# Attention's softmax scaling moved from VectorE to GpSimd, with GpSimd's program written out head by head

## The chip, the core and the metric

The kernel runs on one core of a Trainium2 chip. The metric is device time in microseconds (us) of the whole program, two layers of a small network. Engines are called by these names: PE is TensorE, DVE is VectorE, ACT is ScalarE, POOL is GpSimd, SP is SyncE, which here issues DMAs only. Each engine runs its own program in order; they meet through semaphores: one instruction raises a count when it is done, another waits for a count.

## The reference, cut to what matters

```python
q = (x @ wq).reshape(B, S, H, hd)            # B 2, S 512, H 16 heads, hd 128
k = x @ wk; v = x @ wv                       # one key and value head for all
scores = einsum('bthd,btkd->bhtk', q, k_sel) * hd ** -0.5   # 32 keys per row
p = softmax(scores, axis=-1)
o = einsum('bhtk,btkd->bthd', p, v_sel)
x = x + o.reshape(B, S, H * hd) @ wo + ffn(xn)              # ffn: experts, top 2
```

The layer ahead of this attention picks the keys; the expert block (`ffn`) runs just before the attention stage, and its rows are fetched and added to the residual during it. The second layer (a state-space scan and a gated MLP) comes after.

## The kernel before

The program is a row of blocks with a barrier between them. The block in question is attention. It goes through 32 heads, 16 of the first batch row and 16 of the second, h = 0 to 31. Of each head there are four row tiles j of 128 queries; since attention is causal and the keys are masked by `index`, tile j has (j+1)*128 columns: 128, 256, 384 and 512.

Each matmul operand in full precision is kept as a high and a low part, so one product is three matmuls (`matmul3`, lines 57 to 59), and each operand needs a copy (the high part) and a subtraction (the low part).

A head goes through these steps: PE projects queries (`project`, weights `wq_h`, `wq_l`); ACT copies the high part (`query`, line 1176), DVE subtracts (line 1226); PE makes scores (`score`); DVE adds the mask and takes the row's extreme (`masked`, line 1234); ACT takes the exponential and the row sum (`exponential`, line 1187); DVE takes the reciprocal of the sum (line 1241) and multiplies the tile by it (line 1243, both in `normalise`); PE turns the tile by transposes (`turn`, line 1118); ACT copies (line 1180) and DVE subtracts (line 1248, `turned`); PE multiplies with the values (`weigh`); ACT and DVE split the result (`weighed`, lines 1193 and 1256); PE multiplies with `wo` (`output`), adding up in PSUM over the 16 heads of a batch row.

The order on each engine is written by hand in a function `step(h, ...)`, which mixes head h with its neighbours. PE does in step h: turn(h,0), project(h+1), turn(h,1), weigh(h-1), score(h+1,0), turn(h,2), score(h+1,1), turn(h,3), output(h-1), score(h+1,2), score(h+1,3). So turn(h,0) opens a head on PE and its project follows at once. Between the batch rows (step 16) PE waits for DVE to add the finished output to the residual (line 1296), and clears the output banks (line 1093).

POOL has the side work, for two heads at a time (`split`): it splits `wq` and `wo` of coming heads into high and low part (line 64 and lines 439, 1026), and one piece of the next layer's weights (`f_raw` into `fw_h`, `fw_l`, lines 1044 and 1046). During the first eight heads it also issues 16 indirect DMAs that fetch the expert rows (`y_pick`, line 1066), and in heads 8 to 23 it weighs them, adds the two picks and adds them to the residual (lines 1073, 1075, 1077). None of these waits for the head in hand, except that a buffer must be free.

Of the kernel before, what the change touches and what calls it, by code (L numbers as in the profile page):

```python
# [66 lines left out]
def two_layers(nc, x, wq_idx, wk_idx, w_iw, wq, wk, wv, wo, w_router, e_weights,  # L67
# [32 lines left out]
    with ExitStack() as top:  # L100
        def sem(name):
            return top.enter_context(nc.semaphore(name))
# [817 lines left out]
        with ExitStack() as c:  # L920
# [19 lines left out]
            FP = 3 * KD * FI // (NB * H // 2)  # L940
            f_raw = s("f_raw", [P, FP])
# [7 lines left out]
            raw_free = sem("a_raw_free")  # L949
# [43 lines left out]
            with nc.Block() as block:  # L993
                @block.sync
                def _(sp):
# [10 lines left out]
                    for b in range(NB):  # L1006
                        with sp.Fori(0 if b else 1, H // 2) as i:
                            for u in range(2):
                                sp.wait_ge(raw_free, b * H + 2 * i + u - 1)
                                load_q(sp, i, u)  # L1010
                                load_o(i, u)
                            sp.wait_ge(f_split, i + b * (H // 2))
                            load_piece(i + b * (H // 2))

                @block.gpsimd
                def _(pool):
                    pool.memset(zero[:, :], 0.0).then_inc(s_zero, 1)

                    def split_o(i, u):

                        pool.wait_ge(o_in[u], 16 * (i + 1))
                        pool.wait_ge(wo_used, 2 * i + (u + 1))
                        pool.sem_inc(stand, 1)
                        split_hi(pool, wo_h[:, u, :], wo_raw[:, u, :]).then_inc(wo_hi, 1)
                        pool.wait_ge(wo_hi, 2 * i + (u + 1))
                        pool.tensor_tensor(wo_l[:, u, :], wo_raw[:, u, :],
                                           wo_h[:, u, :].bitcast(F32), ALU.subtract).then_inc(wo_ready, 1)
                        pool.wait_ge(wq_ready, 2 * i + (u + 1))
                        pool.wait_ge(wo_ready, 2 * i + (u + 1))
                        pool.sem_inc(raw_free, 1)  # L1030

                    def split(i, more=True):


                        if not isinstance(i, int) or i > 0:
                            split_q(pool, i, 1)
                        split_o(i, 0)
                        if more:
                            split_q(pool, i + 1, 0)
                        split_o(i, 1)  # L1040

                        pool.wait_ge(f_in, 16 * (i + 1))
                        piece = bass.ds(i * FP, FP)
                        pool.tensor_copy(fw_h[:, piece], f_raw[:, :]).then_inc(f_hi, 1)
                        pool.wait_ge(f_hi, i + 1)
                        pool.tensor_tensor(fw_l[:, piece], f_raw[:, :], fw_h[:, piece].bitcast(F32),
                                           ALU.subtract).then_inc(f_split, 1)

                    n = [0]

                    def then(ins):
                        n[0] += 1
                        ins.then_inc(y_sum, 1)
                        pool.wait_ge(y_sum, n[0])

                    FETCH = 4
# [3 lines left out]
                    for i in range(FETCH):  # L1062
                        split(i)
                        for j in range(i * NT // FETCH, (i + 1) * NT // FETCH):
                            for m in range(PICKS):
                                pool.indirect_dma_start(
                                    y_pick[m][:, j, :], None, y_dram,
                                    bass.IndirectOffsetOnAxis(slot[:, j, m:m + 1], 0)).then_inc(y_in, 16)
                    for j in range(NT):
                        split(FETCH + j)  # L1070
                        pool.wait_ge(y_in, 16 * NT * PICKS)
                        for m in range(PICKS):
                            then(pool.tensor_scalar(y_pick[m][:, j, :], y_pick[m][:, j, :],
                                                    rw[:, j, m:m + 1], 1.0, ALU.mult, ALU.mult))
                        then(pool.tensor_tensor(y_pick[0][:, j, :], y_pick[0][:, j, :],
                                                y_pick[1][:, j, :], ALU.add))
                        then(pool.tensor_tensor(acc[:, j, :], acc[:, j, :], y_pick[0][:, j, :],
                                                ALU.add))
                    assert n[0] == Y_STEPS * NT
                    with pool.Fori(FETCH + NT, NB * H // 2 - 1) as i:  # L1080
                        split(i)
                    split(NB * H // 2 - 1, more=False)
# [135 lines left out]
                def _(dve):  # L1218
# [40 lines left out]
                    def step(h, u, before, now, after):  # L1259
# [619 lines left out]
```

## Time and profile before

| what | value |
|---|---|
| median of 3 runs | 851.78 us (845.38 to 853.24) |
| profiled execution, first to last instruction | 849.6 us |
| PE busy | 679.9 us, 80% of the span |
| DVE busy | 682.9 us, 80% |
| ACT busy | 402.7 us, 47% |
| POOL busy | 373.1 us, 44% |
| DVE line 1243 (the multiplication that is moved), 128 instructions | 64.3 us busy |

The span is that of one profiled execution. The median lies 2.2 us above it, which is what lies around the span in a run. Busy shares are means over stages that are bound by different engines; attention fills the stretch from about 300 to 566 us.

### The profile page before, as it was taken

The numbers are of one execution on the slowest core, as the hardware profiler recorded it, in microseconds if no ns is written. First come the engines' busy times: TensorE is split into PE (matmuls) and PEld (weight loads), VectorE is DVE, ScalarE is ACT, GpSimd is POOL, SyncE is SP. The second block draws the span as 40 slices with busy tenths as digits, with TensorE's granted clock in tenths as the row PEclk, the third lists the DMA queues.
The fourth block names the chain that finished last, engine by engine and source line by source line (L and its number), as shares of the span: only waits on it lengthen the run. The fifth ranks groups of instructions, "written<-read, shape, count | busy, mean of one in ns | idle before, by whom it ended". The sixth has DMA issues, their size and how long they took to land. (4 is left out here: it accounts for less than half of the span.)

```text
span 849.6 us, 13662 instructions
## 1 busy us (share of the span) xinstructions
PE 679.9 (80%) x3598; PEld 547.5 (64%) x3599; DVE 682.9 (80%) x1421; ACT 402.7 (47%) x883; POOL 373.1 (44%) x408
## 2 busy tenths in 40 slices
PE   4899997999999889999989999976554575457434
PEld 3788885565555578888878888864343464356324
DVE  6489987455455378998978898887899999999996
ACT  2376665222222156666646656644852553455240
POOL 5111463001001155565563444315266786767574
PEclk9999998999999999999999999996776876687667
DMA  6344361111111122221111111100111100110001
GB/s 224 105 163 144 135 236 36 31 38 50 37 37 44 42 66 71 62 77 47 34 56 35 46 34 56 34 9 18 41 52 47 50 25 25 49 47 27 25 0 50
DMA packets 36912, 51.13 MB, mean 60 GB/s; under 512 B 4608, under 2 KB 32064, under 8 KB 35856
## 3 DMA queue, kind: packets, MB, share of 16 engines
q1 hardware_dynamic: 34288, 43.67, 15.8%
q0 software_dynamic: 2592, 7.08, 2.4%
q8 instruction: 15, 0.25, 0.1%
q14 instruction: 17, 0.14, 0.1%
HBM read 41.49 MB, written 9.24 MB: 60 GB/s over the span
## 5 line engine op out<-in xcount | busy, mean ns | idle before, releaser
L1187 ACT ACTIVATE sc<-sc,nmax 128x128 f32<-128x128 f32 (+3 forms) x128 | 71.5, 559 | 47.2 <-DVE nmax L1234 47.1
L804 PE MATMUL ps<-ew,xT 128*128 x184 | 86.9, 616 | 4.5 <-issue 2.5
L1472 POOL TENSOR_TENSOR dbx<-xdt,index 128x2048 f32<-128x2048 f32 x15 | 71.5, 4767 | 34.3 <-PE ps L1569 33.1
L1487 POOL TENSOR_TENSOR acc<-acc,hc 128x512 f32<-128x512 f32 x16 | 69.0, 4314 | 39.1 <-DVE acc L1780 29.3
L1722 DVE TENSOR_TENSOR_SCAN dbx<-da,dbx 128x2048 f32<-128x2048 f32 x16 | 76.1, 4759 | 0.2 <-DVE dbx L1815 0.2
L768 POOL DMA_DIRECT2D y_scratch<-e_y x22 | 12.0, 546 | 134.0 <-DVE e_y L866 134.0
L64 POOL TENSOR_SCALAR wq_h<-wq_raw 128x256 fp32r<-128x256 f32 x48 | 19.8, 412 | 109.9 <-PE ps L59 62.6
L1243 DVE TENSOR_SCALAR sc<-sc,rrec 128x128 f32<-128x128 f32 (+3 forms) x128 | 64.3, 502 | 4.5
L1547 PE MATMUL ps<-ident,f_hid 128*128 128x128 f32 x64 | 15.7, 427 | 63.8 <-DVE f_hid L1772 57.0
L1234 DVE CUSTOM_DVE_ANT_0 sc<-ps,index 128x128 f32<-128x128 f32 (+3 forms) x128 | 62.0, 485 | 5.1 <-PE ps L59 1.3
L1248 DVE TENSOR_TENSOR pT_l<-ps,pT_h 128x128 fp32r<-128x128 f32 (+3 forms) x128 | 62.0, 485 | 3.2 <-ACT pT_h L1180 0.6
L1180 ACT ACTIVATE pT_h<-ps 128x128 fp32r<-128x128 f32 (+3 forms) x128 | 55.1, 431 | 19.2 <-PE ps L1118 16.6
L591 DVE SCALAR_TENSOR_TENSOR index<-irelu,small,index 128x128 f32<-128x128 f32 (+3 forms) x128 | 63.4, 554 | 0.8 <-ACT irelu L567 0.2
L804 PEld LDWEIGHTS ps<-ew,xT 128*128 128x128 f32 x184 | 33.8, 194 | 44.1 <-issue 44.1
L57 PE MATMUL ps<-xnT_h,wq_h 128*128 128x512 f32 x128 | 54.8, 428 | 5.4 <-DVEq L1219 1.7
L859 DVE TENSOR_TENSOR e_hid<-e_gate,ps 128x512 f32<-128x512 f32 x23 | 15.8, 687 | 53.4 <-ACT e_gate L842 53.4
L1569 PE MATMUL ps<-ident,dbx 128*128 128x128 f32 x256 | 36.2, 295 | 28.1 <-DVE acc L1734 19.9
L1118 PE MATMUL ps<-ident,sc 128*128 128x128 f32 x320 | 57.3, 277 | 0.9 <-DVE pT_l L1248 0.4
L567 ACT ACTIVATE irelu<-ps 128x128 f32<-128x128 f32 (+3 forms) x128 | 51.9, 437 | 11.1 <-PE ps L59 6.5
L1547 PEld LDWEIGHTS ps<-ident,f_hid 128*128 128x128 f32 x64 | 12.6, 223 | 66.9 <-DVE f_hid L1772 59.8
L1569 PEld LDWEIGHTS ps<-ident,dbx 128*128 128x128 f32 x256 | 32.1, 154 | 32.0 <-DVE dbx L1722 17.2
L58 PE MATMUL ps<-xnT_l,wq_h 128*128 128x512 f32 x128 | 51.8, 405 | 0.0
(238 smaller groups left out, 2229.4 us busy)
## 6 DMA issues: line engine op xcount, KB each, us to landing
ew<-in_L_experts SPq DMA_DIRECT2D x8, 1536.0 KB
index<-b_scratch SPq DMA_DIRECT2D x16, 512.0 KB, 3.7
wq_raw<-in_L_attn_wq SPq DMA_DIRECT2D x32, 128.0 KB, 2.2
wo_raw<-in_L_attn_wo SPq DMA_DIRECT2D x32, 128.0 KB, 2.0
f_raw<-in_L_mlp SPq DMA_DIRECT2D x16, 192.0 KB, 2.4
slots_scratch<-zero_row SPq DMA_DIRECT2D x1, 2944.0 KB, 11.0
xg<-slots_scratch SPq DMA_DIRECT2D x23, 128.0 KB, 2.0
y_scratch<-e_y POOLq DMA_DIRECT2D x22, 128.0 KB, 2.1
```

The source lines that it names most:

```text
L591: dve.scalar_tensor_tensor(index[:, j, 0:width(j)], relu[:, j % NR, 0:width(j)], small[:, j, bass.ds(h, 1)], index[:, j, 0:width(j)], ALU. ...
L804: last = pe.matmul(ps[:, bank, :], xT[:, u, k, :], ewf[:, bass.ds(e * WE + (at + k * HE), HE)], start=k == 0, stop=k == KD - 1)
L1118: last = pe.transpose(ps[:, PT0 + j % 2, n * P:(n + 1) * P], pr[:, u, j, n * P:(n + 1) * P], ident[:, :])
L1180: act.activation(pT_h[:, u, 0:j + 1, j * P:(j + 1) * P], ps[:, PT0 + j % 2, 0:width(j)].rearrange("p (c t) -> p c t", t=P), ACT.Copy).then ...
L1187: act.activation(pr[:, u, j, 0:width(j)], sc[:, u, j, 0:width(j)], ACT.Exp, bias=nmax[:, u, j:j + 1], scale=-1.0, accum_out=rowsum[:, u, j ...
L1234: dve.tensor_tensor_reduce(sc[:, u, j, 0:width(j)], ps[:, S0 + j % 2, 0:width(j)], index[:, b * TB + j, 0:width(j)], -SCALE, 3e38, ALU.add ...
L1243: dve.tensor_scalar(pr[:, u, j, 0:width(j)], pr[:, u, j, 0:width(j)], rrec[:, u, j:j + 1], None, ALU.mult).then_inc(pr_ready, 1)
L1248: dve.tensor_tensor(pT_l[:, u, 0:j + 1, j * P:(j + 1) * P], ps[:, PT0 + j % 2, 0:width(j)].rearrange("p (c t) -> p c t", t=P), pT_h[:, u, ...
L1472: pool.tensor_tensor(dbx[:, u, :, :], xdt[:, :, :], bcast[:, u:u + 1, :].broadcast_to([P, CH, TOK]), ALU.mult).then_inc(dbx_ready[u], 1)
L1487: pool.tensor_tensor(acc[:, VT:, :], acc[:, VT:, :], hc[:, u, :, :], ALU.add).then_inc(y_pool, 1)
L1569: last = pe.transpose(ps[:, ST + g, (2 * m + k) * P:(2 * m + k + 1) * P], dbx[:, u, k, (2 * g + m) * P:(2 * g + m + 1) * P], ident[:, :])
L1722: dve.tensor_tensor_scan(h, da[:, u, :, :, :].rearrange("p k b t -> p (k b t)"), h, 0.0, ALU.mult, ALU.add).then_inc(s_scan, 1)
```

## The change

DVE keeps the reciprocal (`invert`), POOL does the multiplication (`normalise`, line 1035 of the changed kernel) on the same tiles. POOL's program of this block, which was a run of two-head pieces and a loop, becomes one list of 32 heads without a loop: per head the multiplication of tile 3, the split of `wo`, the split of `wq` for the head after next, one share of side work (`extra`), and the multiplications of tiles 0 to 2 of the next head. SP's loads are issued in a matching order, each behind the split that frees its buffer. PE and ACT keep their order. Lines from about 941 on shift by 1 to 18: the transposes of line 1118 are at 1136 in the changed kernel, DVE's 1226, 1234, 1241, 1248 and 1256 at 1244, 1252, 1259, 1263 and 1271.

```diff
-                    for b in range(NB):
-                        with sp.Fori(0 if b else 1, H // 2) as i:
-                            for u in range(2):
-                                sp.wait_ge(raw_free, b * H + 2 * i + u - 1)
-                                load_q(sp, i, u)
-                                load_o(i, u)
-                            sp.wait_ge(f_split, i + b * (H // 2))
-                            load_piece(i + b * (H // 2))
+                    for h in range(2, NB * H + 2):
+                        if h < NB * H:
+                            sp.wait_ge(wq_ready, h - 1)
+                            load_q(sp, h % H // 2, h % 2)
+                        if 3 <= h < NB * H + 1:
+                            sp.wait_ge(wo_ready, h - 2)
+                            load_o((h - 1) % H // 2, (h - 1) % 2)
+                        if h % 2 == 1:
+                            n = h // 2
+                            if n < PIECES:
+                                sp.wait_ge(f_split, n)
+                                load_piece(n)
...
-                    def split(i, more=True):
-                        if not isinstance(i, int) or i > 0:
-                            split_q(pool, i, 1)
-                        split_o(i, 0)
-                        if more:
-                            split_q(pool, i + 1, 0)
-                        split_o(i, 1)
...
+                    def split_o(h):
+                        u = h % 2
+                        pool.wait_ge(o_in[u], 16 * (h // 2 + 1))
+                        pool.wait_ge(wo_used, h + 1)
                         split_hi(pool, wo_h[:, u, :], wo_raw[:, u, :]).then_inc(wo_hi, 1)
+                        pool.wait_ge(wo_hi, h + 1)
                         pool.tensor_tensor(wo_l[:, u, :], wo_raw[:, u, :],
                                            wo_h[:, u, :].bitcast(F32), ALU.subtract).then_inc(wo_ready, 1)
+                    def normalise(h, j):
+                        u = h % 2
+                        pool.wait_ge(r_ready, TB * h + j + 1)
+                        pool.tensor_scalar(pr[:, u, j, 0:width(j)], pr[:, u, j, 0:width(j)],
+                                           rrec[:, u, j:j + 1], 1.0, ALU.mult, ALU.mult)\
+                            .then_inc(pr_ready, 1)
+                    def piece_hi(i):
                         pool.wait_ge(f_in, 16 * (i + 1))
+                        pool.tensor_copy(fw_h[:, i * FP:(i + 1) * FP], f_raw[:, :]).then_inc(f_hi, 1)
+                    def piece_lo(i):
+                        hi = fw_h[:, i * FP:(i + 1) * FP]
                         pool.wait_ge(f_hi, i + 1)
+                        pool.tensor_tensor(fw_l[:, i * FP:(i + 1) * FP], f_raw[:, :], hi.bitcast(F32),
                                            ALU.subtract).then_inc(f_split, 1)
+                    def weighted(j):
+                        for m in range(PICKS):
+                            pool.tensor_scalar(y_pick[m][:, j, :], y_pick[m][:, j, :],
+                                               rw[:, j, m:m + 1], 1.0, ALU.mult, ALU.mult).then_inc(y_sum, 1)
+                    def combined(j):
+                        pool.wait_ge(y_sum, Y_STEPS * j + 2)
+                        pool.tensor_tensor(y_pick[0][:, j, :], y_pick[0][:, j, :],
+                                           y_pick[1][:, j, :], ALU.add).then_inc(y_sum, 1)
+                        pool.wait_ge(y_sum, Y_STEPS * j + 3)
+                        pool.tensor_tensor(acc[:, j, :], acc[:, j, :], y_pick[0][:, j, :],
+                                           ALU.add).then_inc(y_sum, 1)
+                    def extra(h):
+                        if h % 2 == 0 and h // 2 < PIECES:
+                            piece_hi(h // 2)
+                        elif h % 2 == 1 and h // 2 < PIECES:
+                            piece_lo(h // 2)
+                        if h < NT:
+                            for m in range(PICKS):
+                                pool.indirect_dma_start(
+                                    y_pick[m][:, h, :], None, y_dram,
+                                    bass.IndirectOffsetOnAxis(slot[:, h, m:m + 1], 0)).then_inc(y_in, 16)
+                        elif h < 2 * NT + TB:
+                            j, lower = divmod(h - NT, 2)
+                            if lower:
+                                combined(j)
+                            else:
+                                pool.wait_ge(y_in, 16 * NT * PICKS)
+                                weighted(j)
+                        elif h < 2 * NT + 2 * TB + TB:
+                            j, lower = divmod(h - NT, 2)
+                            if j < NT and lower:
+                                combined(j)
+                            elif j < NT:
+                                weighted(j)
                     for u in range(2):
                         pool.wait_ge(y_out[u], 16 * ((BLOCKS - u) // 2))
                     pool.wait_ge(y_last, 16)
+                    for j in range(3):
+                        normalise(0, j)
+                    for h in range(NB * H):
+                        normalise(h, 3)
+                        split_o(h)
+                        if h + 2 < NB * H:
+                            split_q(pool, (h + 2) // 2, (h + 2) % 2)
+                        extra(h)
+                        if h + 1 < NB * H:
+                            for j in range(3):
+                                normalise(h + 1, j)
...
-                    def normalise(h, u, j):
+                    def invert(h, u, j):
                         dve.wait_ge(exp_ready, TB * h + (j + 1))
                         dve.reciprocal(rrec[:, u, j:j + 1], rowsum[:, u, j:j + 1]).then_inc(r_ready, 1)
-                        dve.wait_ge(r_ready, TB * h + (j + 1))
-                        dve.tensor_scalar(pr[:, u, j, 0:width(j)], pr[:, u, j, 0:width(j)],
-                                          rrec[:, u, j:j + 1], None, ALU.mult).then_inc(pr_ready, 1)
                     def turned(h, u, j):
                         dve.wait_ge(pt_hi, TB * h + (j + 1))
@@ -1263,13 +1278,13 @@
                             norm_stats(dve, 0, norm2)
                         if now is not None:
-                            normalise(h, u, 2)
+                            invert(h, u, 2)
                         if after is not None:
                             query(h + 1, v)
                         if now is not None:
                             turned(h, u, 0)
                             turned(h, u, 1)
-                            normalise(h, u, 3)
+                            invert(h, u, 3)
                         if before is not None:
                             weighed(h - 1, v)
                         if after is not None:
@@ -1281,8 +1296,8 @@
                         if now is not None:
                             turned(h, u, 3)
                         if after is not None:
-                            normalise(h + 1, v, 0)
-                            normalise(h + 1, v, 1)
+                            invert(h + 1, v, 0)
+                            invert(h + 1, v, 1)
                             masked(h + 1, v, after, 2)
                             masked(h + 1, v, after, 3)
                         if last:
```

What it moves shows in the programs. Each row is one instruction: line, operation, what it writes and reads, size, and the semaphores it waits for. On POOL, in the heads in which the expert rows are added (`xn` and `y_pick` are the two picks), this stood before:

```order
L64 TENSOR_SCALAR wq_h<-wq_raw 128x256 [waits a_wq_ready,a_wo_ready,a_q_in0,a_q_ps]
L439 TENSOR_TENSOR wq_l<-wq_raw,wq_h 128x256 [waits a_wq_hi]
L64 TENSOR_SCALAR wo_h<-wo_raw 128x256 [waits a_o_in1,a_wo_used]
L1026 TENSOR_TENSOR wo_l<-wo_raw,wo_h 128x256 [waits a_wo_hi]
L1044 CAST fw_h<-f_raw 128x384 [waits a_wq_ready,a_wo_ready,f_in]
L1046 TENSOR_TENSOR fw_l<-f_raw,fw_h 128x384 [waits f_hi]
L1073 TENSOR_SCALAR xn<-xn,rw 128x256 [waits a_y_in]
L1073 TENSOR_SCALAR y_pick<-y_pick,rw 128x256 [waits a_y_sum]
L1075 TENSOR_TENSOR xn<-xn,y_pick 128x256 [waits a_y_sum]
L1077 TENSOR_TENSOR acc<-acc,xn 128x256 [waits a_y_sum]
```

The same place on POOL in the changed kernel, from tile 3 of an odd head to tile 3 of the next (`sc` is the tile of probabilities, `rrec` the reciprocals, `a_r` the semaphore that DVE raises with each of them):

```order
L1035 TENSOR_SCALAR sc<-sc,rrec 128x512 [waits a_r]
L64 TENSOR_SCALAR wo_h<-wo_raw 128x256 [waits a_wo_used,a_o_in1]
L1029 TENSOR_TENSOR wo_l<-wo_raw,wo_h 128x256 [waits a_wo_hi]
L64 TENSOR_SCALAR wq_h<-wq_raw 128x256 [waits a_q_in1,a_q_ps]
L439 TENSOR_TENSOR wq_l<-wq_raw,wq_h 128x256 [waits a_wq_hi]
L1046 TENSOR_TENSOR fw_l<-f_raw,fw_h 128x384 [waits f_hi]
L1056 TENSOR_TENSOR xn<-xn,y_pick 128x256 [waits a_y_sum]
L1059 TENSOR_TENSOR acc<-acc,xn 128x256 [waits a_y_sum]
L1035 TENSOR_SCALAR sc<-sc,rrec 128x128 [waits a_r]
L1035 TENSOR_SCALAR sc<-sc,rrec 128x256 [waits a_r]
L1035 TENSOR_SCALAR sc<-sc,rrec 128x384 [waits a_r]
L1035 TENSOR_SCALAR sc<-sc,rrec 128x512 [waits a_r]
```

Between the multiplication of tile 3 and that of tile 0 of the next head there now stand five to seven other instructions of the same queue. On DVE, the first half of a head before:

```order
L1241 RECIPROCAL rrec<-rowsum 128x1 [waits a_exp]
L1243 TENSOR_SCALAR sc<-sc,rrec 128x384 [waits a_r]
L1226 TENSOR_TENSOR qT_l<-ps,qT_h 128x512 [waits a_q_hi]
L1248 TENSOR_TENSOR pT_l<-ps,pT_h 128x128 [waits a_pt_hi]
L1248 TENSOR_TENSOR pT_l<-ps,pT_h 128x2x128 [waits a_pt_hi]
L1241 RECIPROCAL rrec<-rowsum 128x1 [waits a_exp]
L1243 TENSOR_SCALAR sc<-sc,rrec 128x512 [waits a_r]
```

And on DVE in the changed kernel:

```order
L1259 RECIPROCAL rrec<-rowsum 128x1 [waits a_exp]
L1244 TENSOR_TENSOR qT_l<-ps,qT_h 128x512 [waits a_q_hi]
L1263 TENSOR_TENSOR pT_l<-ps,pT_h 128x128 [waits a_pt_hi]
L1263 TENSOR_TENSOR pT_l<-ps,pT_h 128x2x128 [waits a_pt_hi]
L1259 RECIPROCAL rrec<-rowsum 128x1 [waits a_exp]
```

The multiplications are gone from DVE's queue; the reciprocal of tile 3 keeps its place behind the three subtractions.

## Rows read from the trace of the kernel before

**Rows 1.** 20 us inside attention: busy PE, PEld, DVE, ACT, POOL; then granted clock.

```profile
480.00:500.00 20.00, 19.91 (x138) 17.95 (x137) 18.41 (x57) 13.16 (x38) 11.85 (x19) 1.00 0.16 46
```

**Rows 2.** PE's order in time: the transposes that open heads 0, 16, 17, 18, 19, 31.

```profile
301.81 0.41 PE L1118 MATMUL ps<-ident,sc 128*128 128x128 f32 x1
...
431.23 0.27 PE L1118 MATMUL ps<-ident,sc 128*128 128x128 f32 x1
...
444.21 0.42 PE L1118 MATMUL ps<-ident,sc 128*128 128x128 f32 x1
...
453.27 0.27 PE L1118 MATMUL ps<-ident,sc 128*128 128x128 f32 x1
...
461.31 0.27 PE L1118 MATMUL ps<-ident,sc 128*128 128x128 f32 x1
...
557.78 0.49 PE L1118 MATMUL ps<-ident,sc 128*128 128x128 f32 x3
```

**Rows 3.** ACT's and DVE's order in time within head 18 (start, duration, instruction).

```profile
454.99 0.60 ACT L1176 ACTIVATE qT_h<-ps 128x512 fp32r<-128x512 f32 x1 [0.58 <-PE ps L59]
...
455.62 0.69 DVE L1226 TENSOR_TENSOR qT_l<-ps,qT_h 128x512 fp32r<-128x512 f32 x1 [0.72 <-ACT qT_h L1176]
456.23 0.79 DVE L1248 TENSOR_TENSOR pT_l<-ps,pT_h 128x128 fp32r<-128x128 f32 x2
456.94 0.15 DVE L1241 RECIPROCAL rrec<-rowsum 128x1 f32<-128x1 f32 x1
```

**Rows 4.** DVE's groups by shape in attention: busy us, mean ns.

```profile
L1243 DVE TENSOR_SCALAR sc<-sc,rrec 128x384 f32<-128x384 f32 x32 | 21.9, 684 | 1.1
...
L1243 DVE TENSOR_SCALAR sc<-sc,rrec 128x512 f32<-128x512 f32 x32 | 19.4, 605 | 1.1
...
L1243 DVE TENSOR_SCALAR sc<-sc,rrec 128x128 f32<-128x128 f32 x32 | 9.2, 288 | 1.1
```

**Rows 5.** POOL's groups by shape, whole program: busy us, mean ns, idle before.

```profile
L1026 POOL TENSOR_TENSOR wo_l<-wo_raw,wo_h 128x256 fp32r<-128x256 f32 x32 | 23.6, 738 | 2.7
...
L1046 POOL TENSOR_TENSOR fw_l<-f_raw,fw_h 128x384 fp32r<-128x384 f32 x13 | 13.2, 1012 | 1.0
L64 POOL TENSOR_SCALAR wo_h<-wo_raw 128x256 fp32r<-128x256 f32 x32 | 13.0, 406 | 71.5 <-issue 56.4 <-PE ps L59 12.9 <-DMA wo_raw<-in_L_attn_wo 2.2
...
L1066 POOL DMA_INDIRECT xn<-y_scratch,slot x8 | 8.0, 998 | 1.8 <-issue 1.5
...
L1044 POOL CAST fw_h<-f_raw 128x384 fp32r<-128x384 f32 x13 | 6.6, 506 | 2.1 <-issue 2.1
L1077 POOL TENSOR_TENSOR acc<-acc,xn 128x256 f32<-128x256 f32 x8 | 6.3, 793 | 0.6
...
L1073 POOL TENSOR_SCALAR xn<-xn,rw 128x256 f32<-128x256 f32 x8 | 4.6, 572 | 0.0
L1073 POOL TENSOR_SCALAR y_pick<-y_pick,rw 128x256 f32<-128x256 f32 x8 | 4.0, 494 | 0.8
...
L64 POOL TENSOR_SCALAR w_k_h<-w_k 128x512 fp32r<-128x512 f32 x1 | 0.6, 621 | 5.6 <-DMA w_k<-in_L_attn_wk 5.6
```

**Rows 6.** POOL's order in time, heads 0 and 1.

```profile
302.89 0.41 POOL L64 TENSOR_SCALAR wo_h<-wo_raw 128x256 fp32r<-128x256 f32 x1
303.38 0.73 POOL L1026 TENSOR_TENSOR wo_l<-wo_raw,wo_h 128x256 fp32r<-128x256 f32 x1
...
307.40 0.97 POOL L1066 DMA_INDIRECT y_pick<-y_scratch,slot  x1 [0.30 <-issue]
```

**Rows 7.** PE's order in time: two waits, with idle time and releaser in brackets.

```profile
305.55 0.33 PE L57 MATMUL ps<-kT_h,qT_h 128*128 128x128 f32 x1 [1.19 <-DVE qT_l L1226]
...
441.88 2.53 PE L1093 MATMUL ps<-zero,ident 128*128 128x512 f32 x4 [2.27 <-DVE acc L1296]
```

**Rows 8.** PE busy and granted clock in half microseconds behind those waits.

```profile
306.00:306.50 0.50, 0.50 (x6) 1.00 0.76 242
...
443.50:444.00 0.50, 0.50 (x2) 0.50 0.08 28
```

More of the change, by code:

```diff
@@ L940, in two_layers @@
             FP = 3 * KD * FI // (NB * H // 2)
+            PIECES = NB * H // 2
             f_raw = s("f_raw", [P, FP])
@@ L948, in two_layers @@
             o_in = [sem("a_o_in0"), sem("a_o_in1")]
-            raw_free = sem("a_raw_free")
             wo_hi = sem("a_wo_hi")
@@ L1017, in _ @@
                     pool.memset(zero[:, :], 0.0).then_inc(s_zero, 1)
[L1019 to L1023, printed above, removed]
+                    def split_o(h):
+                        u = h % 2
+                        pool.wait_ge(o_in[u], 16 * (h // 2 + 1))
+                        pool.wait_ge(wo_used, h + 1)
                         split_hi(pool, wo_h[:, u, :], wo_raw[:, u, :]).then_inc(wo_hi, 1)
-                        pool.wait_ge(wo_hi, 2 * i + (u + 1))
+                        pool.wait_ge(wo_hi, h + 1)
@@ L1026, in split_o @@
                         pool.tensor_tensor(wo_l[:, u, :], wo_raw[:, u, :],
                                            wo_h[:, u, :].bitcast(F32), ALU.subtract).then_inc(wo_ready, 1)
-                        pool.wait_ge(wq_ready, 2 * i + (u + 1))
-                        pool.wait_ge(wo_ready, 2 * i + (u + 1))
-                        pool.sem_inc(raw_free, 1)
-                    def split(i, more=True):
-                        if not isinstance(i, int) or i > 0:
-                            split_q(pool, i, 1)
-                        split_o(i, 0)
-                        if more:
-                            split_q(pool, i + 1, 0)
-                        split_o(i, 1)
+                    def normalise(h, j):
[4 more added lines that the diff above has]
+                            .then_inc(pr_ready, 1)
@@ L1042, in split @@
+                    def piece_hi(i):
                         pool.wait_ge(f_in, 16 * (i + 1))
-                        piece = bass.ds(i * FP, FP)
-                        pool.tensor_copy(fw_h[:, piece], f_raw[:, :]).then_inc(f_hi, 1)
+                        pool.tensor_copy(fw_h[:, i * FP:(i + 1) * FP], f_raw[:, :]).then_inc(f_hi, 1)
+                    def piece_lo(i):
+                        hi = fw_h[:, i * FP:(i + 1) * FP]
                         pool.wait_ge(f_hi, i + 1)
-                        pool.tensor_tensor(fw_l[:, piece], f_raw[:, :], fw_h[:, piece].bitcast(F32),
+                        pool.tensor_tensor(fw_l[:, i * FP:(i + 1) * FP], f_raw[:, :], hi.bitcast(F32),
@@ L1047, in split @@
                                            ALU.subtract).then_inc(f_split, 1)
[L1051 to L1058, printed above, removed]
+                    def weighted(j):
+                        for m in range(PICKS):
+                            pool.tensor_scalar(y_pick[m][:, j, :], y_pick[m][:, j, :],
+                                               rw[:, j, m:m + 1], 1.0, ALU.mult, ALU.mult).then_inc(y_sum, 1)
@@ L1061, in _ @@
                     pool.wait_ge(y_last, 16)
[L1062 to L1082, printed above, removed]
+                    for j in range(3):
[9 more added lines that the diff above has]
+                                normalise(h + 1, j)
                 @block.tensor
```

## The prediction

> **What bounds the kernel now.** I read the busy table by engine first, inside the stretch that the change touches. In 20 us of attention PE is busy for 19.91 us at the full clock, DVE for 18.41, POOL for 11.85 [rows 1]. So DVE is nearly full, POOL is not, and the stage goes at PE's pace. The order in time on PE says the same: turn(18,0) begins at 453.27 and turn(19,0) at 461.31, one head in 8.04 us [rows 2]. From the first head (301.81) to the last (557.78) it takes 255.97 us for 31 heads, 8.26 on average; the turn of the batch row alone (heads 16 to 17, 431.23 to 444.21) takes 12.98, and the head behind it 9.06 [rows 2]. Without these two, 29 heads take 233.9 us, 8.07 each. So there is next to nothing for a lighter DVE to free as long as PE is fed: even if every head came down from 8.07 to the 8.04 of head 18, that were 1 us, and if the residual at the batch turn came sooner, at most the 2.27 us that PE waits there [rows 7].
>
> What the reader must look for, then, is not how much work goes from DVE, but whether the multiplication still comes in time. I follow one head on ACT and DVE [rows 3], with T for the start of turn(h,0) (T = 453.27). ACT copies the projected queries at T+1.72, DVE subtracts at T+2.35 and then makes two subtractions of turned tiles from T+2.96; the reciprocal of tile 3 ends at 457.09, T+3.82, and the multiplication of tile 3 can follow. Every link of this chain is a matmul, a copy or a subtraction that the change leaves where it is, and DVE had been idle for 0.72 us just before it. A lighter DVE doesn't shorten it.
>
> **The change part by part.** DVE loses 128 multiplications, and its reciprocals stay. Of its time in attention that is about a fifth, but by the paragraph above it lies beside PE's work: worth 0 to 3 us, and I take 0.
>
> POOL gains them. What one costs there no row shows. The nearest rows are multiplications of other tiles on POOL: 256 columns by constants 0.406 us, 512 columns by constants 0.621, 256 columns by a number per row 0.572 and 0.494 [rows 5]. Constants give (0.621 - 0.406) / 256 = 0.84 ns a column, so 0.30 us for 128 columns and 0.62 for 512; a number per row adds 0.09 to 0.17. I take 0.40 for tile 0 and 0.72 for tile 3, nearest to the rows with a number per row; the bounds are 0.30 to 0.47 and 0.62 to 0.79. Between two instructions POOL leaves 0.08 us (0.41 long, but the next begins 0.49 later) [rows 6].
>
> The cost that decides is the order. POOL works its queue strictly in turn. In step h the queue is now: tile 3 of head h, split of wo, split of wq, the extra work, tiles 0 to 2 of head h+1. PE can't begin head h+1 before tile 0 of it is scaled. So there is a new ring: turn(h,0), project, ACT's copy, DVE's three subtractions, reciprocal, POOL's tile 3, the two splits, the extra work, POOL's tile 0, turn(h+1,0). Its length, step by step:
> - turn(h,0) to POOL's start on tile 3: 3.87 (3.82 and a small hand-over).
> - tile 3: 0.72 + 0.08 = 0.80.
> - split of wo and of wq, each 0.41 + 0.08 and 0.74 (taken for both from wo) = 1.23, together 2.46 [rows 5, 6].
> - tile 0 and the hand-over to PE: 0.40 + 0.08 = 0.48.
>
> That is 7.61 us plus the extra work, against 8.07 of PE's own. The extra work differs by head [rows 5, 6]:
> - every even head: the high part of a piece, 0.51 + 0.08 = 0.59; every odd head its low part, 1.01.
> - heads 0 to 7 as well: two indirect DMAs, 1.00 and 0.30 of idle each, 2.60.
> - heads 8 to 23, even: two products, 0.57 + 0.49 + 0.16 = 1.22; odd: two additions, 2 x 0.79 = 1.58, which I round to 1.6.
>
> So the ring gives per head 10.80 and 11.22 (heads 0 to 7, even and odd), 9.42 and 10.22 (8 to 23), 8.20 and 8.62 (24 to 30). At the batch turn PE's own 12.98 is longer and stays. Sum: 4 x 10.80 + 4 x 11.22 = 88.1; 7 x 9.42 + 8 x 10.22 + 12.98 = 160.7; 4 x 8.20 + 3 x 8.62 = 58.7; together 307.4, against 255.97 before. **The new order costs about 51 us.** In that, the head behind the batch turn goes at the ring's 10.22, not at 9.06.
>
> Its bounds: with the multiplications at their low ends the ring is 0.20 shorter, with the high ends 0.14 longer, over 30 heads -6 to +4, so 45 to 55 us.
>
> The trace shows multiplication by constants on POOL at 0.621 us for 512 columns, 1.03 times DVE's mean of 0.605 [rows 4, 5]. The Trainium skill (GPSIMD Engine Reference, section 3.1, Elementwise — side-by-side cycle accounting) speaks against this change: elementwise work on GpSimd is about twice as slow as on VectorE. The trace's row lies far below that; what it would do here is a rival below.
>
> SP's loads are moved with the splits: each waits for the split that frees its buffer, one to two heads ahead of its use. Before, with a like lead, POOL waited 2.2 us in all 32 heads for wo's loads [rows 5], so I cost them at nothing; if a wq load came late, it would stand in the ring as it is, since the split of wq is a link of it. POOL's first wait for the expert rows' stores is over before its splits begin, at 302.89 at the latest [rows 6], and costs PE at most 1 us at head 0.
>
> **The clock.** PE will now idle in each head: 1.4 to 3.2 us in heads 0 to 23, 0.1 to 0.6 in the last. The trace shows what idling does. A wait of 1.19 us left the granted clock at 1.00 (2.4 GHz) [rows 7, 8]; after one of 2.27 us it was 0.50 (1.2 GHz) at 443.5 [rows 7, 8]. The price of one fall is the head behind that wait, 9.06 instead of 8.04 us, so 1.0 [rows 2], and only where it covers the projection, which is a link of the ring; matmuls later in a head have slack up to POOL's lateness. Heads 1 to 7 and the eight odd ones of 8 to 23 idle for 2.1 us or more, near the row with a fall: 15 heads. The even ones idle for 1.4, near the row without. I take 15 x 1.0 x two thirds = 10 us; the bounds are 0 and 24 x 1.0 = 24.
>
> **Sum.** 851.78 + 51 + 10 = 912.8; I say 912. Against the profiled execution's span that is 849.6 + 61 = 910.6, and the median stands 2.2 us above it.
>
> **The rivals.**
> - *The clock falls in each head.* The idle time recurs before each projection. For it: the row after 2.27 us. Against it: the row after 1.19. It gives 851.78 + 51 + 24 = 927, with slow multiplications 931. The Trainium skill (TensorE: Matmul & The Clock Gate, section HAM oscillation — how this bites in real kernels) describes such a pattern, in which short work between recurring waits starts at the low clock each time. The trace agrees for the wait of 2.27 us, not for that of 1.19.
> - *POOL multiplies at half of DVE's pace.* Tile 3 would take 2 x 0.605 = 1.21 and tile 0 2 x 0.288 = 0.58 [rows 4], the ring 0.67 more, 20 us over 30 heads: 932. For it: POOL's subtractions of 256 columns take 0.738, of 384 1.012 [rows 5], about that pace. Against it: the multiplication of 512 at 0.621.
> - *POOL is in time, the change is neutral.* From the end of tile 3 on POOL (T+4.67) to tile 0's latest start (T+8.04 - 0.48 = T+7.56) there are 2.9 us, and the splits need 2.46. It holds if the extra work costs less than 0.4 us in a head, or if the splits run ahead. For it: POOL has 8 us idle in 20 [rows 1]. Against it: the idle time lies behind tiles 0 to 2, where the queue waits for the reciprocal of tile 3, and can't be used for what stands behind that wait. It gives 849 to 856.
> - *Only part of the lateness shows*, if an extra instruction is much cheaper in a program without loops, the indirect DMAs above all (16 x 1.3 = 21 us of the sum): 870 to 892.
> - *Faster.* DVE's multiplications of 384 columns take 0.684 us on average, longer than those of 512 at 0.605 [rows 4], so they wait for something in some heads; without them DVE runs ahead and the small hitches of PE go. That is bounded by the 3 us of the first part: 848 to 851; to pass 1% it would need 8.5, which the rows don't hold.
>
> **How the numbers follow.** About 1% (8.5 us) is what a measurement of this kernel can tell from no change. Chances: forecast, 896 to 922, 0.50; clock in each head, to 935, 0.21; half pace, 0.06; part of the lateness, 0.11; neutral, 0.08; faster, 0.04, of which half would be by over 1%. The range of 8 in 10 is 880 to 938: it reaches into the case of a part of the lateness and over the clock's with slow multiplications. Slower by over 1%: 0.50 + 0.21 + 0.06 + 0.11 = 0.88, and 0.02 of the neutral case's edge, 0.90. Faster by over 1%: 0.02. Same: the remaining 0.08.
>
> **What would show it.** In the profile after: POOL's multiplication of 512 columns at 0.6 to 0.8 us; PE's transposes of tile 0 waiting for POOL's line 1035; heads of about 10.8 to 11.2, 9.4 to 10.2 and 8.2 to 8.6 us in the three parts of the stage; POOL idle only ahead of its tile 2 and tile 3; DVE some 60 us less busy and idle for the difference; the granted clock in attention below 1.00 in its first three quarters. Wrong would be, above all: heads near 8.1 us (the ring isn't closed), an equal lateness in the last seven heads as in the first (then it is the multiplication itself, not the extra work), or POOL instructions stretched against [rows 5] by DVE's.

## The result and the profile after

The changed kernel takes 897.83 us (894.19 to 899.89, 4 runs) against 851.47 us before (4 runs): the ratio is 1.0556, 95% interval 1.0503 to 1.0608, so 46 us slower. The profiled executions have spans of 898.3 and 849.6 us, 48.7 apart.

Busy time by engine, from the page of the changed kernel:

```profile
PE 695.5 (77%) x3598; PEld 554.8 (62%) x3599; DVE 625.0 (70%) x1293; ACT 404.2 (45%) x883; POOL 433.6 (48%) x536
```

DVE has 58 us less, POOL 60 more: the work moved as the diff says. Twenty us inside attention, columns as in [rows 1]:

```profile
500.00:520.00 20.00, 17.63 (x111) 15.04 (x110) 10.59 (x36) 10.30 (x29) 12.79 (x23) 1.00 0.14 36
```

DVE went from 18.41 to 10.59 us, and PE, which had been full, idles for 2.4. What PE waits for stands in the list of waits of the whole stage, 300 to 610 us (who waits, for whom: us in total, times, longest):

```profile
POOL sc L1035 <- DVE rrec L1259: 109.7, 43, 6.6
...
PE ps L1136 <- POOL sc L1035: 37.1, 28, 2.8
```

PE waits for POOL 28 times, about once a head, and POOL itself waits for DVE for 110 us. No engine is full; that fits a ring, in which each engine waits for another. PE's order in time, the transposes that open heads 0, 2, 3, 4, 12, 13, 14, 26, 27, 28 and 31, answers [rows 2] (in brackets the idle time before and its releaser):

```profile
302.91 0.33 PE L1136 MATMUL ps<-ident,sc 128*128 128x128 f32 x1
...
324.43 0.33 PE L1136 MATMUL ps<-ident,sc 128*128 128x128 f32 x1 [2.76 <-POOL sc L1035]
335.80 0.33 PE L1136 MATMUL ps<-ident,sc 128*128 128x128 f32 x1 [1.62 <-POOL sc L1035]
346.85 0.33 PE L1136 MATMUL ps<-ident,sc 128*128 128x128 f32 x1 [2.79 <-POOL sc L1035]
...
429.29 0.33 PE L1136 MATMUL ps<-ident,sc 128*128 128x128 f32 x1 [1.75 <-POOL sc L1035]
438.11 0.33 PE L1136 MATMUL ps<-ident,sc 128*128 128x128 f32 x1 [0.61 <-POOL sc L1035]
448.12 0.33 PE L1136 MATMUL ps<-ident,sc 128*128 128x128 f32 x1 [1.73 <-POOL sc L1035]
...
563.54 0.33 PE L1136 MATMUL ps<-ident,sc 128*128 128x128 f32 x1 [0.26 <-POOL sc L1035]
571.57 0.27 PE L1136 MATMUL ps<-ident,sc 128*128 128x128 f32 x1
579.96 0.33 PE L1136 MATMUL ps<-ident,sc 128*128 128x128 f32 x1 [0.24 <-POOL sc L1035]
...
604.43 0.49 PE L1136 MATMUL ps<-ident,sc 128*128 128x128 f32 x3
```

The 31 heads take 301.52 us, against 255.97 before: 45.6 of the 48.7 us between the two spans are here. Head 3, with indirect DMAs, takes 11.05 (335.80 to 346.85), heads 12 and 13 take 8.82 and 10.01, heads 26 and 27 8.03 and 8.39. POOL's queue in head 12, from tile 3 to tile 0 of the next:

```profile
433.26 0.69 POOL L1035 TENSOR_SCALAR sc<-sc,rrec 128x512 f32<-128x512 f32 x1 [3.01 <-DVE rrec L1259]
433.92 0.40 POOL L64 TENSOR_SCALAR wo_h<-wo_raw 128x256 fp32r<-128x256 f32 x1
434.41 0.73 POOL L1029 TENSOR_TENSOR wo_l<-wo_raw,wo_h 128x256 fp32r<-128x256 f32 x1
435.12 0.41 POOL L64 TENSOR_SCALAR wq_h<-wq_raw 128x256 fp32r<-128x256 f32 x1
435.60 0.74 POOL L439 TENSOR_TENSOR wq_l<-wq_raw,wq_h 128x256 fp32r<-128x256 f32 x1
436.29 0.51 POOL L1041 CAST fw_h<-f_raw 128x384 fp32r<-128x384 f32 x1
436.78 0.48 POOL L1051 TENSOR_SCALAR xn<-xn,rw 128x256 f32<-128x256 f32 x1
437.23 0.48 POOL L1051 TENSOR_SCALAR y_pick<-y_pick,rw 128x256 f32<-128x256 f32 x1
437.69 1.48 POOL L1035 TENSOR_SCALAR sc<-sc,rrec 128x128 f32<-128x128 f32 x3
```

The whole ring can be read off. POOL starts on tile 3 at 433.26, 3.97 after turn(12,0) began at 429.29. Tile 3 takes 0.66 to the next start, the two splits 2.37, the piece 0.49, the two products 0.91, and 0.42 after tile 0's start PE begins the next head at 438.11: together 8.82. And ahead of tile 3 POOL stood idle for 3.01 us, with this same work queued behind the wait.

What POOL's multiplications cost, by shape (busy us, mean ns), which no row of before had:

```profile
L1035 POOL TENSOR_SCALAR sc<-sc,rrec 128x512 f32<-128x512 f32 x32 | 22.1, 692 | 95.8 <-DVE rrec L1259 95.8
...
L1035 POOL TENSOR_SCALAR sc<-sc,rrec 128x128 f32<-128x128 f32 x32 | 12.0, 375 | 6.3 <-DVE rrec L1259 6.0
```

Against DVE's means of 605 and 288 [rows 4] that is 1.14 and 1.30 times as long. But DVE's means contain waiting for GpSimd (the last section shows it): its shortest took 485 and 285, and against these it is 1.43 and 1.32 times. GpSimd's instruction also multiplies a second time, by 1.0; what that costs was not tried.

### The profile page after: what moved, and what is told of

Same layout as the page of the kernel before. It is cut to its first block and busy times, and to the rows that moved or that the text cites. A ratio compares the mean times of both kernels' runs of the same rounds, so it can differ in the third digit from the quotient of the medians.

```text
span 898.3 us, 13382 instructions
## 1 busy us (share of the span) xinstructions
PE 695.5 (77%) x3598; PEld 554.8 (62%) x3599; DVE 625.0 (70%) x1293; ACT 404.2 (45%) x883; POOL 433.6 (48%) x536
## 5 line engine op out<-in xcount | busy, mean ns | idle before, releaser
L1035 POOL TENSOR_SCALAR sc<-sc,rrec 128x128 f32<-128x128 f32 (+3 forms) x128 | 67.0, 532 | 110.5 <-DVE rrec L1259 109.7
L1502 POOL TENSOR_TENSOR acc<-acc,hc 128x512 f32<-128x512 f32 x16 | 70.8, 4427 | 39.2 <-DVE acc L1795 28.9
L1136 PE MATMUL ps<-ident,sc 128*128 128x128 f32 x320 | 60.7, 289 | 37.2 <-POOL sc L1035 37.1
L1487 POOL TENSOR_TENSOR dbx<-xdt,index 128x2048 f32<-128x2048 f32 x15 | 69.8, 4652 | 35.0 <-PE ps L1584 33.8
L1244 DVE TENSOR_TENSOR qT_l<-ps,qT_h 128x512 fp32r<-128x512 f32 x32 | 22.1, 691 | 92.2 <-ACT qT_h L1194 92.2
L1136 PEld LDWEIGHTS ps<-ident,sc 128*128 128x128 f32 x320 | 37.5, 143 | 57.6 <-POOL sc L1035 49.8
```

The source lines that it names most:

```text
L1035: pool.tensor_scalar(pr[:, u, j, 0:width(j)], pr[:, u, j, 0:width(j)], rrec[:, u, j:j + 1], 1.0, ALU.mult, ALU.mult)\
L1136: last = pe.transpose(ps[:, PT0 + j % 2, n * P:(n + 1) * P], pr[:, u, j, n * P:(n + 1) * P], ident[:, :])
L1487: pool.tensor_tensor(dbx[:, u, :, :], xdt[:, :, :], bcast[:, u:u + 1, :].broadcast_to([P, CH, TOK]), ALU.mult).then_inc(dbx_ready[u], 1)
L1502: pool.tensor_tensor(acc[:, VT:, :], acc[:, VT:, :], hc[:, u, :, :], ALU.add).then_inc(y_pool, 1)
```

## The experiments

The theory: a ring through POOL's queue, as the prediction has it. The rivals: the multiplication on POOL costs by itself, wherever it stands (slower, or one more hand-over); the rewriting of POOL's program and of the loads costs; POOL's total work counts, not its place. The runs e1 to e4 were timed on one chip, e5 to e8 on a second, e9 and e10 on a third, each beside the kernel before; between chips the ratios are what to compare.

**e1_dve_written_out.** Only the rewriting is kept; VectorE multiplies again.

```diff
 dve.reciprocal(rrec[:, u, j:j + 1], rowsum[:, u, j:j + 1]).then_inc(r_ready, 1)
+dve.wait_ge(r_ready, TB * h + (j + 1))
+dve.tensor_scalar(pr[:, u, j, 0:width(j)], pr[:, u, j, 0:width(j)],
+                  rrec[:, u, j:j + 1], None, ALU.mult).then_inc(pr_ready, 1)
...
-                    for j in range(3):
-                        normalise(0, j)
                     for h in range(NB * H):
-                        normalise(h, 3)
                         split_o(h)
...
-                        if h + 1 < NB * H:
-                            for j in range(3):
-                                normalise(h + 1, j)
```

> VectorE multiplies again, right behind each reciprocal; GpSimd's program stays written out head by head, without the multiplications. Theory of the ring (PE's next head waits for GpSimd's queue, in which the splits and the extra work stand ahead of tile 0): the ring is open, PE goes at its own 8.0 us a head, 847 to 856 us. Rival, the rewriting itself (straight program, order of loads) costs the time: stays near 897.

Measured: 843.30 us (10 runs) against 851.29; ratio 0.9926 (0.9877 to 0.9976). The time is below the interval that was expected, and the rewriting by itself is a small gain, not a loss. Behind head 0, and the batch turn apart, heads take 7.93 and 7.97 us by turns:

```profile
414.18 0.27 PE L1130 MATMUL ps<-ident,sc 128*128 128x128 f32 x1
...
422.11 0.27 PE L1130 MATMUL ps<-ident,sc 128*128 128x128 f32 x1
...
430.08 0.27 PE L1130 MATMUL ps<-ident,sc 128*128 128x128 f32 x1
```

So the move costs more than the 46 us that show: from the start of head 0 to that of head 30 the changed kernel takes 293.5 us and e1, which differs only in who multiplies, 243.7. That is 50 us.

**e2_two_slots and e3_tile0_dve** open the ring in two ways, each leaving most multiplications on POOL. e2 changes POOL's order (the piece is taken out of `extra`):

```diff
 normalise(h, 3)
-split_o(h)
 if h + 2 < NB * H:
     split_q(pool, (h + 2) // 2, (h + 2) % 2)
-extra(h)
+piece(h)
 if h + 1 < NB * H:
     for j in range(3):
         normalise(h + 1, j)
+split_o(h)
+extra(h)
```

> GpSimd multiplies; of its other work only the split of wq and the piece of the next weights stay between tile 3 and tile 0 of the next head, while the split of wo and the work on the expert rows come behind tiles 0 to 2. Ring: 3.97 + 0.66 + 1.19 + 0.49 or 1.01 + 0.42 = 6.7 or 7.3 us, below PE's 8.04, so the ring is open; in heads 0 to 7 two indirect DMAs now push tile 3 back by about 1.6 us, in odd heads of 8 to 23 by 0.5: 851 + 17 = 868 (860 to 876). Rival, the multiplication on GpSimd costs by itself (slower, or hand-overs through a third engine): it is still there in full, 890 to 900.

e3 gives tile 0 back to VectorE, and PE's first transpose of a head waits for the new semaphore (that line is left out here):

```diff
 dve.reciprocal(rrec[:, u, j:j + 1], rowsum[:, u, j:j + 1]).then_inc(r_ready, 1)
+if j == 0:
+    dve.wait_ge(r_ready, TB * h + (j + 1))
+    dve.tensor_scalar(pr[:, u, j, 0:width(j)], ..., rrec[:, u, j:j + 1],
+                      None, ALU.mult).then_inc(pr0_ready, 1)
...
-for j in range(3):
+for j in range(1, 3):
     normalise(h + 1, j)
```

> As the changed kernel, but VectorE multiplies tile 0 (128 of 1280 columns). Ring: now tile 1 closes it, and PE needs that 1.5 us later; 7.48 us and the extra work against 9.5: late by 1.1 to 1.6 us in heads 0 to 7, 0.4 in the odd ones of 8 to 23, not at all elsewhere: 851 + 14 = 865 (858 to 872). Rival, the multiplication costs by itself: nine tenths of the columns are still on GpSimd, 890 to 896.

Measured: e2 865.55 us, ratio 1.0179 (1.0133 to 1.0225); e3 861.06, ratio 1.0123 (1.0075 to 1.0171). Both lie in the ranges of the ring and 24 us or more below those of the rival. In e2 what is left shows where it was expected, as a wait ahead of tile 3 (four transposes) in the heads with indirect DMAs:

```profile
327.17 0.66 PE L1139 MATMUL ps<-ident,sc 128*128 128x128 f32 x4 [1.52 <-POOL sc L1035]
...
330.30 0.27 PE L1139 MATMUL ps<-ident,sc 128*128 128x128 f32 x1
...
336.58 0.66 PE L1139 MATMUL ps<-ident,sc 128*128 128x128 f32 x4 [1.51 <-POOL sc L1035]
...
339.71 0.27 PE L1139 MATMUL ps<-ident,sc 128*128 128x128 f32 x1
```

**e4_spread** should keep every multiplication on POOL and cost nothing: the expert rows' work is spread over all heads, `split_q` and one share of it stand ahead of tiles 0 to 2, `split_o` and the piece behind them.

```diff
 def extra(h):
+    half, n = divmod(h % H, H // 2)
+    j, m = h // H * TB + n // 2, n % 2
+    if half == 0:
+        pool.indirect_dma_start(y_pick[m][:, j, :], ...)    # one a head
+    elif m == 0:
+        pool.wait_ge(y_in, 16 * PICKS * TB * (h // H + 1))
+        weighted(j)
+    else:
+        combined(j)
```

> All multiplications on GpSimd; the split of wq and one share of the expert rows' work (one indirect DMA, or one tile's products or sums, spread over all 32 heads) stand between tile 3 and tile 0, the split of wo and the piece behind tiles 0 to 2. Ring: 3.97 + 0.66 + 1.19 + at most 1.45 + 0.42 = 7.7 us, below PE's 8.04 in every head: 848 to 857, as before the change. Second theory, that a lighter VectorE lets PE run faster once POOL is in time: below 845. Rival, the multiplication costs by itself: 890 to 900.

Measured: 879.36 us, ratio 1.0362 (1.0308 to 1.0415): none of the three. From head 9 on, the batch turn apart, nearly every second head was in time (8.0 to 8.1), the others took 9.5 to 10.0; before that most were late. In POOL's order in time the late head shows a releaser that I had not counted, a load:

```profile
415.55 1.01 POOL L1046 TENSOR_TENSOR fw_l<-f_raw,fw_h 128x384 fp32r<-128x384 f32 x1
416.54 0.69 POOL L1035 TENSOR_SCALAR sc<-sc,rrec 128x512 f32<-128x512 f32 x1
419.62 0.40 POOL L64 TENSOR_SCALAR wq_h<-wq_raw 128x256 fp32r<-128x256 f32 x1 [2.39 <-DMA wq_raw<-in_L_attn_wq]
```

and SP's issues say why:

```profile
416.59 0.33 SPq L997 DMA_DIRECT2D f_raw<-in_L_mlp  x1
416.96 0.43 SPq L429 DMA_DIRECT2D wq_raw<-in_L_attn_wq  x1
```

The wq load stands in SP's queue behind the load of the next piece, which waits for the low part of the last one, and that I had moved to the end of the head. SP issues both as soon as it ends (416.56), and the split of wq, now a link between tile 3 and tile 0, gets its data 3 us later. In the whole stage POOL waits 33.8 us for wq's loads, in 14 heads.

**e5_spread_loads** mends that alone: SP's loads in the order of the splits that free their buffers.

```diff
+for h in (2, 3):
+    sp.wait_ge(wq_ready, h - 1); load_q(sp, h // 2, h % 2)
+for h in range(NB * H):
+    if h + 4 < NB * H: sp.wait_ge(wq_ready, h + 3); load_q(sp, ...)
+    if h + 2 < NB * H: sp.wait_ge(wo_ready, h + 1); load_o(...)
+    if h % 2 == 1: sp.wait_ge(f_split, (h + 1) // 2); load_piece(...)
```

> As e4_spread, with SP's loads in the order in which the splits now free their buffers (the wq load no longer queued behind the wait for the piece). Ring theory, with e4's lateness put down to the late wq load alone: every head at 7.93 to 8.0 us, the stage from head 0 to head 30 in 243 to 246 us as in e1, the time 838 to 850. If POOL's multiplications cost by themselves, the odd heads stay near 9.7. If the lighter VectorE helped PE, heads below 7.9.

Measured: 848.63 us (10 runs) against 853.72, ratio 0.9978 (0.9937 to 1.0018). All 128 multiplications are on POOL, it waits for no load of wq any more, and the loss is gone:

```profile
412.79 0.27 PE L1134 MATMUL ps<-ident,sc 128*128 128x128 f32 x1
...
420.75 0.27 PE L1134 MATMUL ps<-ident,sc 128*128 128x128 f32 x1
...
428.69 0.27 PE L1134 MATMUL ps<-ident,sc 128*128 128x128 f32 x1
```

Heads of 7.96 and 7.94 us, as in e1, with PE busy throughout and DVE not (20 us, columns as in [rows 1]):

```profile
480.00:500.00 20.00, 20.00 (x128) 17.71 (x127) 13.09 (x44) 12.46 (x35) 14.87 (x26) 1.00 0.21 58
```

So the multiplication on POOL costs nothing by itself here, and DVE's freed time brings nothing: from head 0 to head 30 it is 243.4 us, in e1 243.7.

**e6_pad_in and e7_pad_out** put the same two instructions, which clear a scratch tile, at two places of POOL's queue in heads 24 to 30 of the changed kernel:

```diff
 extra(h)
+if 24 <= h < 31:                        # e6: ahead of tile 0
+    for m in range(2): pool.memset(pad[:, :, :], 0.0)
 if h + 1 < NB * H:
     for j in range(3):
         normalise(h + 1, j)
+if 24 <= h < 31:                        # e7: behind tiles 0 to 2
+    for m in range(2): pool.memset(pad[:, :, :], 0.0)
```

> The changed kernel, with two extra GpSimd instructions (a scratch tile is cleared, some 2.0 us together) in heads 24 to 30, just ahead of tile 0 of the next head. Ring: these seven heads grow from 8.0 and 8.4 to about 9.9 and 10.4 us, the time by 13 to 14, to 911. Rival, GpSimd's total work or its multiplications count and not the place: it is idle for over a third of these heads, so 898 as before.

> The same two instructions in the same heads, but behind tiles 0 to 2, where the queue waits for the reciprocal of tile 3. Ring: they fill idle time, the heads stay at 8.0 and 8.4 and the time at 898. Rival, total work counts: the same as e6_pad_in, 898 or 911 in both.

Measured on one chip: e6 909.60 us, e7 898.60; ratios to before 1.0651 (1.0593 to 1.0709) and 1.0535 (1.0493 to 1.0577). In e6 heads 25 and 26 grow to 10.44 and 9.82, where the changed kernel has 8.45 and 8.03:

```profile
555.74 0.33 PE L1143 MATMUL ps<-ident,sc 128*128 128x128 f32 x1 [1.64 <-POOL sc L1037]
...
566.18 0.33 PE L1143 MATMUL ps<-ident,sc 128*128 128x128 f32 x1 [2.15 <-POOL sc L1037]
...
576.00 0.33 PE L1143 MATMUL ps<-ident,sc 128*128 128x128 f32 x1 [1.66 <-POOL sc L1037]
```

In e7 they stay at 8.43 and 8.01. The two instructions, 1.96 us together, lie in POOL's wait ahead of tile 3, of which 0.22 us are left:

```profile
555.40 0.27 PE L1143 MATMUL ps<-ident,sc 128*128 128x128 f32 x1
...
563.83 0.33 PE L1143 MATMUL ps<-ident,sc 128*128 128x128 f32 x1 [0.25 <-POOL sc L1037]
...
571.84 0.27 PE L1143 MATMUL ps<-ident,sc 128*128 128x128 f32 x1
```

```profile
557.19 1.96 POOL L1107 MEMSET pad<- 128x1024 f32 x2
559.37 0.69 POOL L1037 TENSOR_SCALAR sc<-sc,rrec 128x512 f32<-128x512 f32 x1 [0.22 <-DVE rrec L1266]
```

The same work on the same engine costs 11 us or nothing, by its place in the queue alone.

**e8_apart, e9_before_apart, e10_spread_apart.** e1's ten runs fall into two groups, 837.4 to 840.3 and 846.3 to 848.6. The trace of one of the lower ones differs from before in the block behind attention: there VectorE's four subtractions `xnT_l` ran beside products of 2048 columns on GpSimd before and took 11.12 us; in e1 they were over first, in about 3. (The upper group has no trace.) One wait on POOL keeps them apart: in e8 on e1, in e9 on the kernel before, in e10 on e5.

```diff
+pool.wait_ge(xt_lo, NT // 2)
 pool.tensor_tensor(xd, xn[:, :, :], dskip[:, :, :].broadcast_to([P, NT, D]), ALU.mult)
```

> As e1 (VectorE multiplies, GpSimd's program written out), and in the block behind attention GpSimd waits for VectorE's four subtractions before its first product of 2048 columns. Theory: the 8 to 10 us by which executions of e1 differ (837 or 848) come from these subtractions standing behind that product: all executions at 836 to 841. Rival, the spread comes from elsewhere: both values stay.

> The kernel before with nothing changed in attention, and e8's wait alone. If the wait removes VectorE's stand behind GpSimd's long product whatever attention looks like, the time falls from 852 to 842 to 845 and the executions lie closer together; what is left to e8's 838 is the rewriting of GpSimd's program, 4 us. If the wait only helps e1, 852.

> e5_spread_loads (all multiplications on GpSimd, ring open) with e8's wait. Theory: VectorE's freed time is worth nothing in attention, so the same as e8, 836 to 841. If it is worth something, below 835.

Measured: e8 838.21 us (835.86 to 840.18), ratio 0.9830 (0.9786 to 0.9874); e9 843.57, ratio 0.9911 (0.9874 to 0.9947); e10 839.58 (838.21 to 839.72), ratio 0.9869 (0.9801 to 0.9938). No run of e8 or e10 (four each) lies in e1's upper group, and the kernel before gains from the wait too, so this has nothing to do with the change; e8 against e9 leaves 5 to 7 us for the rewriting, by medians and by ratios. e8 has the lowest median of all, and e10, with VectorE's time freed, is not below it; their intervals overlap.

What decides between the two groups is, as far as the traces go, a load; why it sometimes lands late was not tried. GpSimd's queue in this block opens with the split of `w_xs`. Where that load landed 1.9 to 2.1 us after its issue and the wait was not there (the kernel before, the changed one, e2 to e7), the products began beside the subtractions; in e1 it landed after 3.7 us, and they did not. So the wait itself is tested best in e10: there the load came in 2.1 us, and GpSimd stood 3.45 us for `xnT_l`. In the traced runs of e8 and e9 the load was late (3.5 and 3.7 us), and the wait held GpSimd for 0.59 us in e8 and not at all in e9. The four subtractions before and in e8, from the groups by shape (mean ns last ahead of the second bar):

```profile
L1786 DVE TENSOR_TENSOR xnT_l<-dbx,xnT_h 128x512 fp32r<-128x512 f32 x4 | 11.1, 2838 | 0.0
```

```profile
L1799 DVE TENSOR_TENSOR xnT_l<-dbx,xnT_h 128x512 fp32r<-128x512 f32 x4 | 3.5, 889 | 0.2 <-ACT dbx L1655 0.2
```

## Why the prediction was right, and where it missed

The time lay in the range, 14 us below the forecast of 912, and the mechanism was the one forecast. By its steps:

- **What bounds the kernel.** Right: with the ring open (e5, e10) a VectorE that is busy for 13 us in 20 instead of 18 gives the same heads as e1. The bound of 3 us on the gain held: e5's 243.4 us against e1's 243.7. That 4 to 5 us lay in the rewriting I had not seen, and had put it at nothing without a reason: behind head 0 there are heads of up to 8.46 us before and 7.97 at most in e1; the batch turn takes 12.2 instead of 13.0 us, with no slow head behind it. Which part of the rewriting does this was not tried.
- **The ring.** Right in kind: e2 and e3 open it, e6 lengthens heads 24 to 29 by 1.8 to 2.1 us with 1.96 us of work, e7 doesn't.
- **The ring's size.** The first step that missed. For heads 0 to 29 I had 299 us and measured 293.5, some 3.6 of which is the clock, so the ring's term was 9 us too long. The links from turn(h,0) to tile 3 (3.97 for 3.87) and tile 0 (0.42 for 0.48) were close. The extra work was not: products 0.91 for 1.22, sums 1.5 for 1.6 (427.36 to 428.87 in head 11), and I had charged 0.08 us between most instructions, where the rows show it only in front of one that waits for the one just before (433.92 and 0.40 long, the next at 434.41), and none between independent ones (436.29 and 0.51 long, the next at 436.78).
- **The clock.** The second step that missed: forecast 10 us for falls in about ten heads, measured some 4. Behind 16 waits of 1.2 to 2.8 us at the start of a head or at the batch turn there are four falls, so the rival of a fall in each head is out. The heads with these falls are 11.4 for 10.5, 11.0 for 10.5, 10.1 for 8.8 and 10.9 for 10.0. The waits were shorter than forecast in heads 8 to 23 (0.6 and 1.7 to 1.8 instead of 1.4 and 2.2), and those that came did not all count: of the waits of 2.76 to 2.79 us, that at 324.43 was followed by 1.2 GHz and that at 346.85 was not (half microseconds, PE busy and granted clock as in [rows 1]):

```profile
348.50:349.00 0.50, 0.50 (x5) 0.46 (x4) 0.00 (x0) 0.36 (x1) 0.00 (x0) 1.00 0.21 76
...
325.50:326.00 0.50, 0.50 (x2) 0.35 (x2) 0.00 (x0) 0.00 (x0) 0.00 (x0) 0.50 0.69 241
```

- **The multiplication on POOL.** 0.692 and 0.375 for 0.72 and 0.40: near, and the rival of half pace fell. The Trainium skill (GPSIMD Engine Reference, section 3.1, Elementwise — side-by-side cycle accounting) has GpSimd at about half of VectorE's pace in an addition of two tiles. This multiplication reads one tile; the trace has it at 1.14 and 1.30 times VectorE's means and 1.43 and 1.32 times its shortest.
- **Loads at nothing.** Right for the changed kernel, where POOL waits for no load, but the reason was weak: I took the 2.2 us of wo's loads before and left out the row of wq's, the load that stands in the ring:

```profile
L64 POOL TENSOR_SCALAR wq_h<-wq_raw 128x256 fp32r<-128x256 f32 x30 | 12.3, 409 | 44.7 <-DMA wq_raw<-in_L_attn_wq 42.6 <-POOL acc L1077 2.0
```

  With the rewritten order of loads 0.4 us of these 42.6 are left in e1 and none in the changed kernel; e4 shows what such waits cost in the ring.
- **Rows misread, without weight in the sum.** The moved 64.3 us are 29% of DVE's 222 us in these heads, not a fifth; POOL's 0.621 us is 1.28 times DVE's shortest of 512 columns, and 1.03 only of a mean with waiting in it; what lies around a span is some 1.6 us (899.89 against 898.3), not 2.2.

## What to carry to other kernels

Busy shares don't tell what a move to an idle engine costs; ask what stands ahead of the moved instruction in that engine's queue, and add up the loop from one use to the next. If the loop is longer than the bound engine's step, put the work that nobody waits for where the queue waits anyhow: here the same instructions cost 50 us in the one order and nothing in the other. When such a queue is reordered, the queue that feeds it must be reordered with it.

## What the runs showed of the hardware that was not expected

An idle PE is not always slowed: waits of about 2.8 us and of 2.27 us were followed by the low clock in some places (324.43; the batch turn before, [rows 7, 8]) and not in others (346.85; the batch turn of e1). At 1.2 us it is the same: behind the wait of 1.19 us in head 0 before the clock stayed at 1.00 [rows 7, 8], behind one of 1.20 us in head 0 of the changed kernel (306.06) it was 0.50 from 308 to 311. PE's wait at the batch turn in e1:

```profile
440.45 1.98 PE L1105 MATMUL ps<-zero,ident 128*128 128x512 f32 x4 [2.27 <-DVE acc L1308]
```

and the half microsecond 2.5 us after that wait; in the kernel before the clock stood at 0.50 from 1.6 to 2.1 us after its wait [rows 7, 8]:

```profile
443.00:443.50 0.50, 0.50 (x4) 0.41 (x3) 0.00 (x0) 0.00 (x0) 0.00 (x0) 1.00 0.95 161
```

The length of one wait doesn't settle it. What else does was not tried here.

Of VectorE's four subtractions of two SBUF tiles of 512 columns, two took 0.68 us and two 5.0 in the kernel before; each long one began 0.4 us after a product of 2048 columns on GpSimd (4.81 and 4.85 us long) and ended 0.6 us after it. In e10, where nothing of GpSimd's ran beside them, all four took 0.68 to 0.69. The Trainium skill (SBUF — State Buffer, section SBUF: two separate sides) says that an operation of VectorE with two SBUF inputs and one of GpSimd that reads SBUF lock each other out for a whole instruction; the trace agrees. In attention, where VectorE's subtractions take one operand from PSUM, they kept their 0.69 us beside a busier POOL.

The multiplication that was moved had been lengthened by GpSimd as well in the kernel before, and this is what its tiles of 384 columns waited for:

```profile
558.88 1.02 POOL L1046 TENSOR_TENSOR fw_l<-f_raw,fw_h 128x384 fp32r<-128x384 f32 x1
558.98 1.14 DVE L1243 TENSOR_SCALAR sc<-sc,rrec 128x384 f32<-128x384 f32 x1
```

In all eleven heads in which GpSimd's subtraction had begun 0.1 us ahead it took 1.12 to 1.15 us; with nothing of GpSimd's beside it, 0.42. So a mean of such an instruction is no price of it: it holds what the other engine did at the time.
